# A second-order attention loop: u's turned rows in a tile of their own, read-backs and first-turn work in another order

## What was changed

u's transposed squares go into a new tile `turned_u` in turns 0 to 29 and into the old place (`turned_again`) in turn 30; the masks of turn j+1 wait for `u_saved` only for j of 30 and above, and `turn_u` itself waits for the save of the turn before. SyncE saves the normalised rows ahead of u's squares in a turn, and reads them back in the next turn behind u's rows; the load of the feed-forward weight `w1t_again` moves from the end of turn 28 to turn 29, behind the two read-backs. In turn 0, `store_k_rows(0)` stands ahead of the third query copy on ScalarE, and the second half of `values(0)` behind the key scores of turn 1 on TensorE.

```diff
--- before.py
+++ after.py
@@ -181,17 +181,23 @@
                 for n in range(2):
                     nc.vector.transpose(tile[:, :, 4 * n:4 * n + 4, :], src[:, :, 4 * n:4 * n + 4, :]).then_inc(self.rows_turned, 1)
 
-            def sp_move(self, sp, slot, tile, count):
-
+            def sp_save(self, sp, tile, count):
 
                 if count:
                     sp.wait_ge(self.rows_landed, 64 * count)
                 sp.wait_ge(self.rows_turned, 2 * (count + 1))
                 sp.dma_start(rows_dram["x"], tile.rearrange("p g n f -> p g (n f)")).then_inc(self.rows_saved, 16)
+
+            def sp_land(self, sp, slot, count):
+
                 sp.wait_ge(self.rows_saved, 16 * (count + 1))
                 for g in range(4):
                     sp.dma_start(self.xn[g * 32:(g + 1) * 32, slot, :, :],
                                  rows_dram["x"].rearrange("(r p) g c -> g p r c", r=4)[g]).then_inc(self.rows_landed, 16)
+
+            def sp_move(self, sp, slot, tile, count):
+                self.sp_save(sp, tile, count)
+                self.sp_land(sp, slot, count)
 
             def landed(self, slot, k):
 
@@ -993,7 +999,9 @@
             MOVED = 2 * NBLK
             causal = place("causal", 100, [P, CHUNK])
             causal_full = sc_b[:, 0, 0:2, :].rearrange("p m t -> p (m t)")
-            turned = sc_a.rearrange("p m h t -> p (m h t)").rearrange("p (t m d) -> p t m d", t=4, m=PAIRS)
+            turned_again = sc_a.rearrange("p m h t -> p (m h t)").rearrange("p (t m d) -> p t m d", t=4, m=PAIRS)
+            turned_u = place("C_turned_u", 96, [P, 4, PAIRS, 32])
+            OWN_TILE = CHUNKS - 2
 
 
             w1t_again = place("D_w1t", 24, [P, DC, FF], FP32R)
@@ -1071,6 +1079,9 @@
 
                 return UB[1][0] if i == CHUNKS - 1 else UB[1][1]
 
+            def turned(j):
+                return turned_u if j < OWN_TILE else turned_again
+
             def u_cols(p, what, n=1):
 
                 return slice(p % 4 * P + what * CHUNK, p % 4 * P + (what + n) * CHUNK)
@@ -1132,7 +1143,7 @@
                 def save_u(j):
                     if j:
                         sp.wait_ge(u_landed, 64 * j)
-                    save_turned(rows_dram["u"], turned, u_turned, u_saved, j)
+                    save_turned(rows_dram["u"], turned(j), u_turned, u_saved, j)
 
                 def land_u(j):
                     if j:
@@ -1146,18 +1157,22 @@
                 for j in range(CHUNKS):
                     if j:
                         land_u(j - 1)
+                        if norm_of(j - 1):
+                            ln.sp_land(sp, norm_of(j - 1) % 2, chunk_moves(norm_of(j - 1) - 2))
+                        if block_of(j - 1) is not None:
+                            ln.sp_land(sp, block_of(j - 1), moves(block_of(j - 1), 0))
+                    if j == CHUNKS - 3:
+                        sp.wait_ge(q_ready, 4 * KQ_BLOCKS)
+                        sp.dma_start(w1t_again[:, :, :].rearrange("p a b -> p (a b)").bitcast(FP32), w1t_dram).then_inc(w1_loaded, 16)
                     if j + 1 < CHUNKS:
                         save_k(j + 1)
                         land_k(j + 1)
+                    if norm_of(j):
+                        ln.sp_save(sp, turned_x, chunk_moves(norm_of(j) - 2))
+                    if block_of(j) is not None:
+                        ln.sp_save(sp, turned_x, moves(block_of(j), 0))
                     if j < LAST_STATE:
                         save_u(j)
-                    if norm_of(j):
-                        ln.sp_move(sp, norm_of(j) % 2, turned_x, chunk_moves(norm_of(j) - 2))
-                    if block_of(j) is not None:
-                        ln.sp_move(sp, block_of(j), turned_x, moves(block_of(j), 0))
-                    if j == CHUNKS - 4:
-                        sp.wait_ge(q_ready, 4 * KQ_BLOCKS)
-                        sp.dma_start(w1t_again[:, :, :].rearrange("p a b -> p (a b)").bitcast(FP32), w1t_dram).then_inc(w1_loaded, 16)
                 sp.wait_ge(v_ready, 2 * CHUNKS)
                 sp.dma_start(wv_hi[:, :, :].rearrange("p a b -> p (a b)").bitcast(FP32), w2t_dram).then_inc(w2_loaded, 16)
                 ln.sp_move(sp, 0, k32, moves(0, 1))
@@ -1431,7 +1446,7 @@
                             pe.wait_ge(gelu_done, 4 if even else 8)
                         change_z(j - 1)
 
-                    for x in range(2):
+                    for x in range(2 if j else 1):
                         if j:
                             pe.wait_ge(o_low, 2 * (j - 1) + x + 1)
                         values(j, x)
@@ -1451,6 +1466,8 @@
                         if j < LAST_STATE:
                             pe.wait_ge(s_added, 4 * (j + 1))
                         out_product(j - 1)
+                    else:
+                        values(j, 1)
 
                 j = CHUNKS
                 for b in range(B):
@@ -1539,6 +1556,8 @@
                         act.wait_ge(hlow_done, n - 3)
                     if n == 0:
                         act.wait_ge(ln.rows_saved, 16 * (moves(1, 0) + 1))
+                    if n == 2:
+                        act.wait_ge(u_saved, 16 * OWN_TILE)
                     nc.scalar.activation(hidden(n), bank[up_bank(n)][:, :], ACT.Gelu, bias=b1_sb[:, f:f + 1]).then_inc(gelu_done, 1)
 
                 def hidden_high(n):
@@ -1562,15 +1581,15 @@
                     for x in range(4):
                         if x == 3 and j:
                             store_u_rows(j - 1)
+                        elif x == 2 and j == 0:
+                            store_k_rows(j)
                         if not blk:
                             hide(x if even else 4 + x)
                         elif even:
                             store_q(blk, x)
                         else:
                             store_k(blk, x)
-                    if j == 0:
-                        store_k_rows(j)
-                    else:
+                    if j:
                         high(j - 1)
                     store_ut(j)
                     for x in range(2):
@@ -1622,9 +1641,11 @@
                                             .rearrange("p n (t i) -> p t n i", i=32)).then_inc(k_turned, 1)
 
                 def turn_u(j):
+                    if j:
+                        dve.wait_ge(u_saved, 16 * j)
                     for b in range(B):
                         dve.wait_ge(ut_done, 4 * j + b + 3)
-                        nc.vector.transpose(turned[:, 2 * b:2 * b + 2, :, :],
+                        nc.vector.transpose(turned(j)[:, 2 * b:2 * b + 2, :, :],
                                             ut[:, b, :, :].rearrange("p m (t i) -> p t m i", i=32)).then_inc(u_turned, 1)
 
                 def add_z(j):
@@ -1751,7 +1772,8 @@
                     elif j == CHUNKS - 1:
                         ln.dve_low_rows(dve, 1, nd)
                     if j + 1 < CHUNKS:
-                        dve.wait_ge(u_saved, 16 * (j + 1))
+                        if j >= OWN_TILE:
+                            dve.wait_ge(u_saved, 16 * (j + 1))
                         mask_scores(j + 1, lambda h: sc_a[:, :, h, :], AB, a_ready, a_masked)
                     else:
                         ln.dve_statistics(dve, 0, 1, nd + 1)
```

## The program it belongs to

```python
x = x + attn_a(layernorm(x), gamma, w_qkva)
x = x + ffn(layernorm(x), W1, b1, W2, b2)
x = x + attn_b(layernorm(x), W_q, W_k, W_v, W_o)
x = x + ffn(layernorm(x), W1, b1, W2, b2)

# attn_b, for every token t, batch b and head h
def step(carry, qkv):
    S_K, C_QV, G = carry
    q_t, k_t, v_t = qkv
    k_C = jnp.einsum('bhk,bhkv->bhv', k_t, C_QV)
    G = G + k_t[..., :, None] * k_C[..., None, :]
    S_K = S_K + k_t[..., :, None] * k_t[..., None, :]
    C_QV = C_QV + q_t[..., :, None] * v_t[..., None, :]
    S_C = jnp.einsum('bhkj,bhjv->bhkv', S_K, C_QV)
    o_t = jnp.einsum('bhk,bhkv->bhv', q_t, S_C - G)
    return ((S_K, C_QV, G), o_t)
```

## Baseline

| what | value |
|---|---|
| median of three runs | 1033.53 us |
| profiled execution | 1030.02 us |
| its span | 1028.3 us |
| TensorE busy (matmuls) | 984.2 us, 96% |
| VectorE busy | 616.3 us, 60% |
| ScalarE busy | 488.2 us, 47% |
| mean share of the DMA queue q1 over 16 engines | 33.6% |
| mean granted TensorE clock, whole span | 0.991 |

### Profiler output for the unedited kernel

The page is one execution under the profiler, slowest core; times in us unless marked ns, Lnnn a source line. Parts: engine busy times, 40 slices in busy tenths (PEclk is TensorE's granted clock), DMA queues, the critical chain, the costliest instruction groups (busy, mean ns, idle before and its releaser), DMA issues.

```text
span 1028.3 us, 41889 instructions
## 1 busy us (share of the span) xinstructions
PE 984.2 (96%) x18990; PEld 896.7 (87%) x18990; DVE 616.3 (60%) x1312; ACT 488.2 (47%) x941; POOL 112.8 (11%) x178
## 2 busy tenths in 40 slices
PE   8999899997999999999999999999999999989998
PEld 6888799997999889989989899899898987778997
DVE  7888887752446555556355546554644646566763
ACT  5676766643344434433443344334343335446663
POOL 2461332220000000000000000000000000032240
PEclk9999999999899999999999999999999999999999
DMA  9422211232233423332433332433342354222321
GB/s 316 151 61 82 83 62 62 83 142 87 92 98 126 147 91 120 130 123 92 139 126 106 128 124 85 146 111 100 126 146 85 106 166 156 95 73 92 124 73 52
DMA packets 76578, 115.84 MB, mean 113 GB/s; under 512 B 8816, under 2 KB 63472, under 8 KB 75376
## 3 DMA queue, kind: packets, MB, share of 16 engines
q1 hardware_dynamic: 76128, 113.15, 33.6%
q10 hardware_dynamic: 272, 0.00, 0.0%
HBM read 60.17 MB, written 52.95 MB: 110 GB/s over the span
## 4 chain that ended last, share of the span: by engine, by line
PE 70%; DMA 12%; DVE 9%; SPq 3%; ACT 3%; issue 2%; POOL 0%; POOLq 0%; DVEq 0%; ACTq 0%
PE bank L256 5%; DMA u_rows_scratch<-sc_and_k 5%; PE bank L257 5%; PE bank L258 5%; PE bank L1250 4%; PE bank L854 3%; PE bank L856 3%; PE bank L1261 3%; PE bank L1276 3%; DMA landed<-u_rows_scratch 3%; PE bank L1354 3%; PE bank L1355 3%; PE bank L837 3%; PE bank L836 3%; PE bank L1336 3%; DMA k_rows_scratch<-k 3%
## 5 line engine op out<-in xcount | busy, mean ns | idle before, releaser
L1620 DVE STREAM_TRANSPOSE k<-kt 128x512 f32<-128x512 f32 x64 | 43.2, 694 | 109.1 <-ACT kt L1488 105.7
L1488 ACT COPY kt<-bank 128x512 f32<-128x512 f32 x64 | 37.5, 586 | 135.5 <-PE bank L258 135.5
L1646 DVE TENSOR_TENSOR ot_lo<-bank,ot_hi 128x512 fp32r<-128x512 f32 x64 | 41.2, 686 | 94.4 <-ACT ot_hi L1511 93.9
L1493 ACT COPY qt<-bank 128x512 f32<-128x512 f32 x64 | 37.5, 586 | 112.8 <-PE bank L258 112.8
L1261 PE MATMUL bank<-qt,state_s 64*64 64x64 f32 x2048 | 73.8, 222 | 12.8 <-DVE xres L1654 12.2
L1261 PEld LDWEIGHTS bank<-qt,state_s 64*64 64x64 f32 x2048 | 66.8, 136 | 19.3 <-issue 14.2
L1498 ACT COPY v_all<-bank 128x512 f32<-128x512 f32 x64 | 37.6, 587 | 90.3 <-PE bank L1242 90.3
L1265 PE MATMUL bank<-qt,state_z 64*64 64x64 f32 x2048 | 74.3, 223 | 2.3 <-issue 1.2
L256 PE MATMUL bank<-ln_xhi,wk_hi 128*128 128x256 f32 x256 | 74.8, 292 | 1.7 <-DVE sc_and_k L1610 1.7
L1310 PE MATMUL bank<-wo_hi,ot_hi 128*128 128x256 f32 x256 | 74.7, 292 | 0.0
L256 PE MATMUL bank<-ln_xhi,wq_hi 128*128 128x256 f32 x256 | 74.3, 290 | 0.0
(11 more groups left out here) (169 smaller groups left out, 2896.3 us busy)
## 6 DMA issues: line engine op xcount, KB each, us to landing
k_rows_scratch<-k SPq DMA_DIRECT2D x32, 512.0 KB, 3.5
k<-k_rows_scratch SPq DMA_DIRECT2D x128, 128.0 KB, 2.9
u_rows_scratch<-sc_and_k SPq DMA_DIRECT2D x31, 512.0 KB, 3.3
landed<-u_rows_scratch SPq DMA_DIRECT2D x124, 128.0 KB, 3.0
ln_xn<-x_rows_scratch SPq DMA_DIRECT2D x88, 128.0 KB, 2.9
x_rows_scratch<-B_turned SPq DMA_DIRECT2D x8, 512.0 KB, 2.6
x_rows_scratch<-C_turned SPq DMA_DIRECT2D x8, 512.0 KB, 4.8
out_dram<-xres SPq DMA_DIRECT2D x16, 256.0 KB, 3.1
```

Of the source, the lines that this page charges most:

```text
L1620: nc.vector.transpose(k32[:, :, pairs, :], kt[:, pairs, j % 2, :, :].rearrange("p n b t -> p n (b t)") .rearrange("p n (t i) -> p t n i", ...
```

## On the chip

Faster: a run takes 2.5% less time than it did.

The changed kernel takes 1008.44 us, the median of four runs between 1007.29 and 1009.58 us. The kernel before, run beside it, takes 1034.28 us (four runs, 1030.42 to 1037.01 us). The ratio is 0.975, with a 95% interval from 0.972 to 0.979: it is faster by 2.5%. The profiled execution of the changed kernel took 1009.58 us, with a span of 1007.9 us; that of before had a span of 1028.3 us, so 20.4 us of the gain can be followed in the two traces. The profiled execution of before took 1030.02 us, less than each of those four runs, so the traces show less than the medians.

The account below looks back on a forecast made before the run. TensorE was taken to bound the loop. Terms of 8 + 10 + 3 + 2 = 23 us, less 2 us given back, led to a forecast of 1012.5 us, range 1004 to 1023 us.

Parts of the forecast that it names:

- That TensorE's gaps and the low clock behind them are all there is to win: Whole loop: TensorE is busy almost throughout, so the change can win only its gaps and the low clock behind them.
- The later turns: Turns after the first: with u's own tile VectorE reaches `add_out` in time, winning 10 of TensorE's 12.2 us wait.
- The first turn: 247 to 268 us: 3.4 us idle, 3.4 us low clock and 1.8 us key-row wait mostly go, together about 8 us.
- Turns 28 and 29: u's rows go first on SyncE, winning about 3 us; as gaps close from 766 to 890 us, clock returns 2 us.
- taken off 2 us: Deduction of 2 us for u's later save in eight turns, meeting transfers, and ScalarE or key rows not ready.
- The rival: SyncE's queue paces the turns, gaps only move, u's save adds 1 us in eight turns: about 1038 us; no separate chance.

## Afterwards

### Why the prediction was right, and where it was not

The main cause: in every turn VectorE waited until u's transposed squares were saved to DRAM before it could mask the scores of the next turn into the same memory. In 11 turns it then came so late to the addition (`add_out`) that frees the bank of TensorE's next products that TensorE stood. With that one wait put back into the changed kernel, the squares still in their own tile, the time went from 1008.4 to 1028.0 us, of 1034.3 us before; TensorE again waited 19.8 us for the addition, against 12.2 us before and 0.7 us in the changed kernel. With SyncE's old order put back as well the kernel took 1024.5 us, and TensorE waited 10.5 us for the addition. With the tile and the moved wait as the only change the kernel took 1013.3 us.

Below, a gain "by turn 2" or "in turn 29" is read from the profiles: it is how much earlier `add_out` starts there. A turn is one of the loop's 32 passes over 64 tokens.

- **That TensorE's gaps and the low clock behind them are all there is to win.** Right. Of the 20.4 us between the two profiles, 14.0 us are TensorE's idle time and 6.4 us its busy time, for the same 18990 matmuls at a mean granted clock of 0.997 instead of 0.991. Busy times of all engines stayed within 1% and TensorE's share of the chain that ended last rose from 70% to 90%.
- **The later turns: 10 of the 12.2 us that TensorE waited for the addition.** Right in mechanism; that the size fits is luck in part. From turn 2 to turn 29 the changed kernel gained 9.9 us, of which 8.5 us were idle time and 1.4 us the clock, which this term didn't count: before, it was 0.83 from 775 to 785 us, behind the longest of these waits. With only VectorE's wait for u's save put back the changed kernel lost 10.3 us over the same turns, and with SyncE's old order put back as well 5.2 us, so one profile of each gives the size only roughly. VectorE now waits at the addition for TensorE, 32.4 us in all, instead of 11.0 us: this is how one sees that the limit has changed sides.
- **The first turn: 8 us, gaps and low clock together.** The size was right, 7.4 us by turn 2, of which 4.8 us were idle time and 2.7 us the clock. The step that failed is how they were shared out among the parts of the change: the prediction gave nearly all to the vanished wait and to the moved half of V, and 1.8 us to the early key rows. Without the early key rows and the moved half of V, 2.9 us of the 7.4 us came back, or 4.9 us in the profile where the clock fell. With both, and VectorE's wait for u's save put back, 0.4 to 0.8 us came back, so the new order inside turn 0 is nearly enough by itself. And with the half of V put back alone the kernel was 0.3 us later at turn 2 (by the medians, 1.2 us slower in all, with overlapping ranges): most of it is the key rows. They are copied 6 us earlier, which lets the next keys be turned and saved earlier; SyncE's save of u, queued behind the keys, starts at 246.93 us instead of 251.43 us. SyncE's timeline of the kernel before, and of the changed kernel with only the wait put back:

```profile
245.58 0.34 SPq L1114 DMA_DIRECT2D k_rows_scratch<-k  x1
249.65 1.73 SPq L1120 DMA_DIRECT2D k<-k_rows_scratch  x4
251.43 0.43 SPq L1114 DMA_DIRECT2D u_rows_scratch<-sc_and_k  x1
```

```profile
242.19 0.34 SPq L1125 DMA_DIRECT2D k_rows_scratch<-k  x1
245.00 1.73 SPq L1131 DMA_DIRECT2D k<-k_rows_scratch  x4
246.93 0.34 SPq L1125 DMA_DIRECT2D u_rows_scratch<-C_turned_u  x1
```

  VectorE's wait for this save is then 2.0 us instead of 4.7 us (3.8 us with SyncE's order put back as well). Two parts of the change cure the same gap in different ways, so what each brings alone (4.6 us for the tile, or 2.5 us where the clock fell; 6.7 to 7.0 us for the new turn 0) sums to more than the 7.4 us of both.
- **Turns 28 and 29: 3 us by SyncE's order, 2 us by the clock.** Right, and the two parts can be told apart: turn 29 gained 5.2 us, of which 3.4 us were TensorE's wait and 1.8 us its clock, which stood at 0.93 in that turn before and at 1.00 after. With SyncE's order put back alone that turn lost 6.1 us, ScalarE stood 6.2 us for u's rows, and the kernel took 1011.7 us. In the turn behind it 2.3 us were given back. The prediction had taken off 2 us for such losses without saying where they would fall, so that this number came out is luck. What TensorE stands for there, the traces don't show: its gaps of 1.1 and 1.3 us have no releaser in the profile (before there was one of 0.8 us).
- **The rival, that SyncE's queue paces the turns and the gaps would only move.** Wrong, except for turn 29: with the wait gone and SyncE's old order kept, the middle turns lost nothing. Its 1038 us was also loosely priced: eight turns at 1 us each on top of 1033.5 us make 1041.5 us, unless some gain is kept.
- **The time.** Forecast 1012.5 us, measured 1008.4 us. The terms add to the 20.3 us by which the last `add_out` starts earlier; the forecast was 21 us, and the medians differ by 25.8 us. The profiled execution of before, 1030.02 us, was faster than the four runs behind that median, and over 26 runs the kernel before took 1024.7 to 1037.9 us, the changed one 1007.3 to 1009.6 us over four. Against the 22 runs of before made later (median 1030.67 us) the gain would be 22.2 us, near what the profiles hold. The spread of the kernel before goes in part with the clock: of these 22 runs, the ten with a mean granted clock of 0.991 or less have a median of 1032.9 us, the eight with 0.993 or more one of 1028.6 us. Why some executions lose more of the clock was not followed; a wait that ends with a DMA in nearly every turn is a possible reason, but only argued.

That the same gap came back turn after turn for want of a place is a case the Trainium skill describes (Perfetto Trace Analysis, section Optimization Strategy): a gap that repeats on the engine that should be saturated can mean there isn't enough memory for the next tile. The traces agree: 12.2 us in 11 turns before, 0.7 us in the changed kernel.

### What to carry to other kernels

Where two values share a place, look at who waits for the place and at what comes behind that wait in its engine's order: here VectorE was busy 60% of the time and still made TensorE wait in 11 turns. Follow one instruction of the loop through two traces; its lead, turn by turn, tells at once which turns a change moved. In a queue that is issued in order, a step taken earlier pulls all behind it forward, and a large load put close ahead of saves can push them back (5.75 and 6.9 us for a save of keys, of 2.7 us in the same turn before), which costs only if somebody waits for them: judge an order together with the waits that stand on it.

### What the runs showed of the hardware

- The granted clock fell after a gap in one execution and not in another with the same instructions: behind the same idle time of 1.8 us in turn 0 it was 0.50, the lower of TensorE's two levels, from 245 to 248 us in one profile and 1.00 in the other, worth 2.1 us at turn 2. The Trainium skill (TensorE: Matmul & The Clock Gate, Part 1) says that how much of a kernel's start falls under the low clock varies from run to run; these two profiles show such a variation behind a gap inside the kernel.
- A save of keys (512 KB) takes 850.48 to 853.16 us, 2.7 us, in the kernel before in turn 29, 5.75 us in the changed kernel with the weight load (1024 KB) just ahead of it, and 6.9 us with the wait put back, where the load was issued 2.1 us ahead of it. They were issued by the same engine, in order. That the weight load made the difference is likely and not shown by itself: behind a read-back of rows without a weight load the same save took 2.7 to 4.7 us. A large load isn't the only thing that goes with it: in the even turns from 2 to 26, where the four read-backs of u's rows (128 KB each) start about 2 to 3 us ahead of the keys' save, that save took 5.7 to 7.2 us in the changed kernel.
